# An eight-core gated cross-attention kernel: the experts' low weights split between GpSimd and VectorE, and one reciprocal per softmax sum

## The chip, the cores and the metric

The kernel runs on all 8 cores of one Trainium2 chip, one launch, each core working on its own 256 of 2,048 tokens. The time is device microseconds of the slowest core. The engines are called PE (TensorE), PEld (its weight loads), DVE (VectorE), ACT (ScalarE), POOL (GpSimd) and SP (the queue that issues DMAs).

## What is computed

Four steps, each added to the tokens through a gate. Cut to what matters here:

```python
def reference(x, ctx, g_xattn, g_ffn, ...):
    x = x + tanh(g_xattn[0]) * attention0(layernorm(x), ctx)   # 16 heads of 16, distance bias
    x = x + tanh(g_ffn[0])   * mx_linear(layernorm(x))          # operands rounded to fp6 blocks
    x = x + tanh(g_xattn[1]) * attention1(layernorm(x), ctx)   # 16 heads of 64
    x = x + tanh(g_ffn[1])   * experts(layernorm(x))            # 8 experts, top 2, GELU
    return x

attn = softmax(q @ k.T * scale + bias); out = attn @ v          # exp(s - max) / sum of exp
h = gelu(tokens @ w1[e]); out_e = h @ w2[e]                     # w1, w2 of every expert
```

Both attentions are over 1,601 keys. The products of the experts and the scores are made of float16 pairs: a number is its float16 value (high) plus the float16 value of what is left (low), and three products stand for one.

## The kernel before, in words

Each engine has its own program, written in order by hand; semaphores tie them together. Within an engine nothing overtakes.

**The two attentions** go through head groups one after the other (`attention(l)` in every engine's program). The first (l = 0) has 4 iterations of 4 heads and 26 units each; the second (l = 1) has 8 iterations `n` of 2 heads and 13 units `u`, one unit for each tile of 128 keys. In a unit PE makes scores (`score`), ACT takes their exponential into a ring of 8 banks `PB` (line 648), and PE multiplies it with the values two units later (`weigh`, line 1386). Between these, PE makes for the next iteration the scores of which DVE takes the largest (`chunk`, DVE line 888), and in iterations 1 to 5 of the second attention it projects keys, values and queries for the iteration after next (the fills, `keys1`, `values1`, `queries1`, with DVE's low halves on line 869). Iterations 0, 6 and 7 have no fills.

**The sum of the exponentials.** In the first attention the values have a column of ones, so `OO` holds the sums. In the second, POOL adds the exponentials of tiles 2 to 12 one after the other into `ACC` (line 520; each addition waits for the one before, through `p_added`); DVE starts each sum with tiles 0 and 1 (`begin_sum`, line 945), and makes all additions of iteration 7 itself (`add_last`, line 973). `denominators` of iteration n stands at unit `den_at` of iteration n + 1 (4 and 3): it waits for all 11 additions, and one matmul with ones (line 1400) spreads the sum over 64 rows and 256 columns of bank 7. DVE takes the reciprocal in four pieces of 64 columns, one per unit (line 911), then `divide` multiplies `OO` with `REC` (line 918), and PE's `output` at `out_at` multiplies with the output weights; DVE adds that to the tokens (line 936).

**The experts' weights.** For expert e, iteration e of the second attention: ACT makes the high half of 1,024 columns (`expert_high`, line 658) at units 5 and 9, DVE makes the low half (`expert_low`, line 960) of both in units 11 and 12. The next expert's weights are loaded by SP into the same place `S` once both low halves are made (`e_low`). Expert 6 belongs to iteration 6; expert 7 has its own place, its high halves are made at units 10 and 12 of iteration 6 and its low halves at units 0 and 1 of iteration 7. The experts' products wait for all of them.

**`keep_clock`** (line 1162) issues matmuls whose result nobody reads, where PE would idle.

## Time and profile before

| what | us |
|---|---|
| median of 3 runs (lowest, highest) | 414.59 (413.18, 416.9) |
| the profiled execution | 413.28 |
| its span on the slowest core (core 0) | 411.5 |
| spans of the other cores | 408.8 to 411.3 |
| second attention, iterations 0 to 7, from exponential to exponential | 15.68, 26.20, then 25.39 four times, 19.12, 15.03 |

The span is from a core's first to its last instruction; 1.8 us of the execution lie outside it. A row of a timeline is: start, length, engine, line, operation, out<-in, shape, count, and in brackets how long the engine had been idle before and who ended that. A row of stretches gives, for each engine, its busy time and its instructions in brackets, then the granted share of TensorE's clock (1.00 is full, 0.50 is half). Ends of matmuls are modelled, so a little more busy time than real is shown for PE.

### The profile page before, as it was taken

The page shows a single profiled execution, that of the slowest core. Times are in us where ns is not written, and L with a number is a line of the kernel's source. Part 1 is how long each engine was busy: PE and PEld are TensorE (multiplying, and loading weights), DVE is VectorE, ACT ScalarE, POOL GpSimd, SP SyncE. Part 2 cuts the span into 40 slices and gives each one's busy share as a digit, 9 for nine tenths or more (in the row PEclk, how much of TensorE's full clock was granted, in tenths as well). Part 3 has the DMA queues.
Part 4 walks back from the last instruction along what each step waited for, and adds up shares of the span by engine and source line. Part 5 has one row for each costly group of instructions (what it writes and reads, how often), then busy time and mean ns, then how long its engine had stood idle before and what let it go on. Part 6 is the DMA issues. An engine that isn't in the chain of part 4 may idle for free.

```text
span 411.5 us, 14265 instructions; the slowest of 8 cores (408.8 to 411.5 us)
## 1 busy us (share of the span) xinstructions
PE 382.5 (93%) x6180; PEld 285.6 (69%) x6180; DVE 316.8 (77%) x607; ACT 253.1 (62%) x477; POOL 166.3 (40%) x162
## 2 busy tenths in 40 slices
PE   5999899998989998889999999999999987999997
PEld 5477665545444586467888788887888756688886
DVE  4779795999936677978978888798897989747443
ACT  2572777686598545876757667586775575225442
POOL 2160220069950400349764764648646693000000
PEclk9699999999999999999999999999999999999999
DMA  6838232231000103110313103131021410000000
GB/s 183 190 70 192 58 109 100 78 106 56 2 3 3 41 2 88 56 42 2 104 41 105 41 4 103 44 104 41 12 95 43 141 65 2 2 2 2 1 2 28
DMA packets 14704, 24.29 MB, mean 59 GB/s; under 512 B 1275, under 2 KB 9852, under 8 KB 14628
## 3 DMA queue, kind: packets, MB, share of 16 engines
q1 hardware_dynamic: 14225, 23.09, 20.1%
q8 instruction: 49, 0.80, 0.8%
q10 hardware_dynamic: 416, 0.28, 0.3%
q14 instruction: 14, 0.11, 0.1%
HBM read 17.37 MB, written 0.26 MB: 43 GB/s over the span
## 4 chain that ended last, share of the span: by engine, by line
PE 57%; DVE 29%; issue 6%; ACT 5%; DMA 2%; POOL 0%; SPq 0%; ACTq 0%; DVEq 0%; POOLq 0%
PE bank L1156 46%; DVE MX L888 12%; PE bank L1386 8%; DVE R L869 3%; DVE REC L911 3%; ACT PB L648 3%; DMA U<-ctx_t 2%; PE bank L1162 2%; DVE U L960 1%; DVE WQ L960 1%; DVE ACC L945 1%; DVE ACC L973 1%; DVE W1H L960 1%; DVE U L869 1%; PE bank L1180 1%
## 5 line engine op out<-in xcount | busy, mean ns | idle before, releaser
L888 DVE TENSOR_REDUCE MX<-bank 128x1 f32<-128x400 f32 (+1 forms) x256 | 132.1, 562 | 33.5 <-PE bank L1156 32.9
L648 ACT ACTIVATE PB<-bank 128x512 f32<-128x512 f32 (+1 forms) x208 | 120.6, 595 | 46.8 <-PE bank L1156 44.3
L520 POOL TENSOR_TENSOR ACC<-ACC,PB 128x512 f32<-128x512 f32 (+1 forms) x77 | 107.0, 1390 | 60.1 <-DVE ACC L945 32.0
L1156 PE MATMUL bank<-U 109*32 109x128 f16 (+4 forms) x1304 | 74.7, 300 | 6.9 <-ACT PB L648 2.7
L1156 PEld LDWEIGHTS bank<-U 109*32 109x32 f16 x1304 | 34.9, 96 | 36.0 <-ACT PB L648 17.8
L1386 PE MATMUL bank<-PB,U 128*32 128x256 f32 (+2 forms) x520 | 49.3, 380 | 0.2 <-ACT PB L648 0.2
L1386 PE MATMUL bank<-PB,R 128*64 128x256 f32 (+1 forms) x312 | 41.7, 380 | 0.0
L1156 PE MATMUL bank<-QA,R 128*64 128x256 f16 x312 | 39.7, 273 | 0.8 <-ACT PB L648 0.5
L1156 PE MATMUL bank<-QB,R 128*64 128x256 f16 x312 | 39.6, 272 | 0.0
L1156 PE MATMUL bank<-W1H,CTH 128*64 128x128 f16 (+2 forms) x338 | 36.7, 219 | 0.0
L1156 PE MATMUL bank<-W1L,CTH 128*64 128x128 f16 (+2 forms) x338 | 36.7, 219 | 0.0
L1156 PE MATMUL bank<-W1H,CTL 128*64 128x128 f16 (+2 forms) x338 | 36.7, 219 | 0.0
L869 DVE SCALAR_TENSOR_TENSOR R<-bank,R 64x400 f16<-64x400 f32 (+1 forms) x48 | 27.6, 576 | 7.8 <-ACT R L582 6.7
L1156 PE MATMUL bank<-R,QA 128*64 128x400 f16 (+3 forms) x176 | 30.6, 337 | 2.5 <-DVE QA L880 1.0
L911 DVE RECIPROCAL REC<-bank 128x64 f32<-128x64 f32 x48 | 24.9, 537 | 9.7 <-PE bank L1156 8.6
L582 ACT ACTIVATE R<-bank 64x400 f16<-64x400 f32 (+1 forms) x48 | 23.9, 499 | 6.7 <-PE bank L1156 6.1
L763 ACT ACTIVATE PB<-bank 128x512 f32<-128x512 f32 (+1 forms) x32 | 17.0, 603 | 17.7 <-PE bank L1156 17.7
L1386 PEld LDWEIGHTS bank<-PB,R 128*64 128x64 f32 (+1 forms) x312 | 23.9, 137 | 5.4 <-ACT PB L648 0.3
L1386 PEld LDWEIGHTS bank<-PB,U 128*32 128x32 f32 (+2 forms) x520 | 22.2, 115 | 6.4 <-ACT PB L648 1.1
L599 ACT ACTIVATE R<-bank 128x512 f32<-128x512 f32 (+1 forms) x24 | 12.1, 514 | 23.0 <-PE bank L1156 23.0
L1156 PEld LDWEIGHTS bank<-W1H,CTH 128*64 128x64 f16 (+2 forms) x338 | 23.9, 107 | 1.2 <-issue 0.8
L1156 PEld LDWEIGHTS bank<-W1L,CTH 128*64 128x64 f16 (+2 forms) x338 | 23.7, 107 | 0.9
(189 smaller groups left out, 774.2 us busy)
## 6 DMA issues: line engine op xcount, KB each, us to landing
S<-w SPq DMA_DIRECT2D x14, 512.0 KB, 4.7
R<-R SPq DMA_DIRECT2D x12, 200.1 KB, 3.1
U<-W1H SPq DMA_DIRECT2D x6, 200.1 KB, 4.5
U<-ctx_t SPq DMA_DIRECT2D x3, 400.0 KB, 9.2
R<-wk SPq DMA_DIRECT2D x2, 512.0 KB, 4.1
R<-wv SPq DMA_DIRECT2D x2, 512.0 KB, 3.6
WQ<-wq SPq DMA_DIRECT2D x2, 512.0 KB, 3.7
WO<-wo SPq DMA_DIRECT2D x2, 512.0 KB, 4.1
```

Of the source, the lines that this page charges most:

```text
L520: nc.gpsimd.tensor_tensor(out=ACC[0:kr, n % 2, :], in0=ACC[0:kr, n % 2, :], in1=PB[0:kr, s % PR, :], op=ALU.add).then_inc(p_added, 1)
L582: nc.scalar.activation(KAB[s][rows, 0, j, c0:c0 + w], bank[rows, 0:w], ACT.Copy, scale=1 / WSCALE).then_inc(kv_hi, 1)
L599: nc.scalar.activation(V1[p % RING][0:kr, t0:t1, :], bank[0:kr, 0:(t1 - t0) * P].rearrange("p (t c) -> p t c", c=P), ACT.Copy, scale=1 / W ...
L648: nc.scalar.activation(PB[0:kr, s % PR, :], SBANK[s % 2][0:kr, :], ACT.Exp, scale=L.scale).then_inc(exp_done[l], 1)
L763: nc.scalar.activation(to[:, half], BANK[i % 4][:, :], ACT.Gelu, scale=1 / WSCALE).then_inc(done, 1)
L869: nc.vector.scalar_tensor_tensor(out=KAB[s][rows, 1, j, c0:c0 + w], in0=bank[rows, 0:w], scalar=1 / WSCALE, in1=KAB[s][rows, 0, j, c0:c0 + ...
L888: nc.vector.tensor_reduce(MX[:, i, qt, ch:ch + 1], MBANK[l][c % len(MBANK[l])][:, 0:w], axis=AX.X, op=ALU.max).then_inc(mx_reduced[l], 1)
L911: nc.vector.reciprocal(REC[:, at], EBANK[:, at]).then_inc(rec_done[l], 1)
L960: nc.vector.scalar_tensor_tensor(out=EW[e][1][:, half], in0=estage[e][:, half], scalar=WSCALE, in1=EW[e][0][:, half], op0=ALU.mult, op1=AL ...
L1156: last = mm(o[at:to], lhs[:, at:to], rhs, **flags)
L1162: mm(bank[:, 0:P], IDF[:, :], IDF[:, :], start=True, stop=True)
L1386: last = mm(OBANK[rows, 0:TC], v, PB[0:kr, s % PR, TC * j:TC * j + TC], start=t == 0, stop=t == KT - 1)
```

## The change

Three edits:

1. The low half of the first 1,024 columns of each expert moves from DVE to POOL. It is made in 4 pieces of 256 columns, each a scaling in place and a subtraction, after the additions of tiles 8, 9, 10 and 11 of that iteration. Expert 7's four pieces stand behind the last addition of iteration 6. DVE keeps the second 1,024 columns, at unit 12 (expert 7: unit 1 of iteration 7).
2. The sums are made as columns: `denominators` uses the data as weights and ones (or one column per head of `SEL`) as the moving operand, so that 8 columns (first attention) or 4 (second) hold all sums. DVE takes one reciprocal of these columns. Two units after `den_at`, a new step of PE, `spread`, multiplies the reciprocals, repeated over a head's rows, with the identity; this fills bank 7 with a factor for each element. `divide` reads it from there, one unit later, at unit 7 (first attention; it was 8) or 6 (second; it was 7).
3. At the end of each attention `spread` stands between the two groups of values (first) or behind 4 `keep_clock` matmuls (second), and the later counts of `keep_clock` go from (7, 3) to (5, 1).

```diff
+        POOL_SLOTS = (8, 9, 10, 11)
-        WARM_START, WARM_OUT, WARM_NORM, WARM_HIGH = 13, (7, 3), 16, 3
+        WARM_START, WARM_SPREAD, WARM_OUT, WARM_NORM, WARM_HIGH = 13, 4, (5, 1), 16, 3
...
+            def expert_low_piece(e, b):
+                at = slice(256 * b, 256 * b + 256)
+                if b == 0:
+                    pool.wait_ge(e_high, 2 * e + 1)
+                nc.gpsimd.tensor_scalar(estage[e][:, at], estage[e][:, at], WSCALE, 0.0, ALU.mult, ALU.add).then_inc(e_scaled, 1)
+                pool.wait_ge(e_scaled, WHALF // 256 * e + b + 1)
+                low = nc.gpsimd.tensor_tensor(out=EW[e][1][:, at], in0=estage[e][:, at], in1=EW[e][0][:, at], op=ALU.subtract)
+                if b == WHALF // 256 - 1:
+                    low.then_inc(e_low, 1)
...
+                    if t in POOL_SLOTS:
+                        expert_low_piece(n, POOL_SLOTS.index(t))
+            for b in range(WHALF // 256):
+                expert_low_piece(NEXP - 1, b)
             inverse_root(3)
...
-                nc.vector.reciprocal(REC[:, at], EBANK[:, at]).then_inc(rec_done[l], 1)
+            def reciprocals(l, n):
+                L = LS[l]
+                dve.wait_ge(den_done[l], n + 1)
+                nc.vector.reciprocal(REC[:, 0:NT * L.heads], EBANK[:, 0:NT * L.heads]).then_inc(rec_done[l], 1)
...
-                last = nc.vector.tensor_tensor(OO[:, 1, at], OO[:, 0, at], REC[:, at], ALU.mult)
+                last = nc.vector.tensor_tensor(OO[:, 1, at], EBANK[:, at], OO[:, 0, at], ALU.mult)
...
-                        if l == 1 and u in split_slots(n)[1]:
-                            expert_low(n, split_slots(n)[1].index(u))
+                        if l == 1 and u == split_slots(n)[1][1]:
+                            expert_low(n, 1)
...
-                    last = tiled(32, EBANK[:, 0:TC], SEL[:, :], OO[:, 0, :], start=True, stop=True)
+                    for qt in range(NT):
+                        at = L0.heads * qt
+                        last = tiled(WIDE0, EBANK[:, at:at + L0.heads], OO[:, 0, P * qt:P * qt + P], SEL[:, 0:P:L0.slot], start=True, stop=True)
...
-                        last = mm(EBANK[64 * j:64 * j + 64, 0:TC], ONES[:, 0:64], ACC[:, n % 2, TC * j:TC * j + TC],
-                                  start=True, stop=True)
+                    for qt in range(NT):
+                        for j in range(2):
+                            at, cols = L1.heads * qt + j, TC * j + P * qt
+                            last = tiled(64, EBANK[:, at:at + 1], ACC[:, n % 2, cols:cols + P], ONES[:, 0:1], start=True, stop=True)
...
+            def spread(l, n):
+                L = LS[l]
+                pe.wait_ge(rec_done[l], n + 1)
+                for qt in range(NT):
+                    for i in range(L.heads):
+                        rows, at = slice(L.slot * i, L.slot * i + L.slot), L.heads * qt + i
+                        last = mm(EBANK[rows, P * qt:P * qt + P], REC[:, at:at + 1].broadcast_to([P, L.slot]), IDF[:, :], start=True, stop=True)
+                last.then_inc(rec_spread[l], 1)
```

The order on POOL, in the iteration of expert 6, before: `ACC<-ACC,PB` are the additions, and the last row of 65 rows is tile 12, whose end the denominators wait for.

```order
L520 TENSOR_TENSOR ACC<-ACC,PB 128x512 [waits acc_begun,exp_done1]
L520 TENSOR_TENSOR ACC<-ACC,PB 128x512 [waits p_added,exp_done1] x9
L520 TENSOR_TENSOR ACC<-ACC,PB 65x512 [waits p_added,exp_done1]
L434 TENSOR_TENSOR RS<-VE,ROOT 128x2 [waits var_ready]
L96 UNCONDITIONAL_BRANCH
```

The same place after the change: `S<-S` is a piece's scaling, `W1H<-S,W1H` its subtraction (expert 6's weights lie in W1H, expert 7's in W1L).

```order
L535 TENSOR_TENSOR ACC<-ACC,PB 128x512 [waits acc_begun,exp_done1]
L535 TENSOR_TENSOR ACC<-ACC,PB 128x512 [waits p_added,exp_done1] x6
L520 TENSOR_SCALAR S<-S 128x256 [waits e_high]
L522 TENSOR_TENSOR W1H<-S,W1H 128x256 [waits e_scaled]
L535 TENSOR_TENSOR ACC<-ACC,PB 128x512 [waits p_added,exp_done1]
...
L520 TENSOR_SCALAR S<-S 128x256
L522 TENSOR_TENSOR W1H<-S,W1H 128x256 [waits e_scaled]
L535 TENSOR_TENSOR ACC<-ACC,PB 65x512 [waits p_added,exp_done1]
L520 TENSOR_SCALAR U<-U 128x256 [waits e_high]
L522 TENSOR_TENSOR W1L<-U,W1L 128x256 [waits e_scaled]
```

All four pieces stand ahead of the addition of tile 12, and expert 7's four behind it.

The order on PE from unit 3 of an iteration of the second attention (with fills), before: L1400 are the denominators of the iteration before, `R,QA` a chunk, `PB,U` values, `QA,U` and `QB,U` scores.

```order
L1400 MATMUL bank<-ACC,ONES 64x256 [waits p_added,x_added1]
L1400 MATMUL bank<-ACC,ONES 64x256
L1156 MATMUL bank<-R,QA 64x400 [waits mx_reduced1]
L1156 MATMUL bank<-R,QA 64x400
L1386 MATMUL bank<-PB,U 64x256 [waits kv_vout,osb_done1,exp_done1]
```

After the change, from the same unit on; the scores and fills of units 4 and 5 stand where rows are left out.

```order
L1172 MATMUL bank<-ONES,ACC 64x1 [waits p_added,x_added1]
L1172 MATMUL bank<-ONES,ACC 64x1 x7
L1172 MATMUL bank<-R,QA 64x400 [waits mx_reduced1]
L1172 MATMUL bank<-R,QA 64x400
...
L1430 MATMUL bank<-IDF,REC 64x128 [waits rec_done1]
L1430 MATMUL bank<-IDF,REC 64x128 x3
L1172 MATMUL bank<-R,QA 64x400 [waits mx_reduced1]
```

The denominators stay where they were and wait for the same semaphore, as 8 narrow matmuls in place of 2 wide ones; four matmuls of 128 columns are added two units later.

## Rows read from the trace of the kernel before

**Rows 1.** The page: busy time of each engine; the chain that ended last.

```profile
PE 382.5 (93%) x6180; PEld 285.6 (69%) x6180; DVE 316.8 (77%) x607; ACT 253.1 (62%) x477; POOL 166.3 (40%) x162
...
PE 57%; DVE 29%; issue 6%; ACT 5%; DMA 2%; POOL 0%; SPq 0%; ACTq 0%; DVEq 0%; POOLq 0%
```

**Rows 2.** Stretches: iterations 0, 3, 6 and 7 of the second attention.

```profile
177.38:193.06 15.68, 14.22 (x182) 10.38 (x180) 12.51 (x22) 11.58 (x22) 9.94 (x8) 1.00 0.00 1
...
244.65:270.04 25.39, 25.27 (x418) 21.19 (x416) 21.68 (x37) 17.77 (x36) 14.99 (x12) 1.00 0.20 60
320.81:339.93 19.12, 17.68 (x212) 12.56 (x210) 16.43 (x27) 12.36 (x21) 15.02 (x12) 1.00 0.34 111
339.93:354.96 15.03, 11.90 (x156) 9.46 (x154) 13.92 (x20) 6.99 (x15) 3.39 (x2) 1.00 0.01 2
```

**Rows 3.** POOL's timeline: its additions in iterations 0, 5 (end) and 6.

```profile
182.11 17.00 POOL L520 TENSOR_TENSOR ACC<-ACC,PB 128x512 f32<-128x512 f32 x11 [5.79 <-DVE ACC L945]
...
319.33 3.69 POOL L520 TENSOR_TENSOR ACC<-ACC,PB 128x512 f32<-128x512 f32 x2 [0.73 <-ACT PB L648]
325.69 17.78 POOL L520 TENSOR_TENSOR ACC<-ACC,PB 128x512 f32<-128x512 f32 x11 [2.66 <-DVE ACC L945]
```

**Rows 4.** PE's timeline around the denominators of iterations 0 and 6.

```profile
199.92 0.63 PE L1400 MATMUL bank<-ACC,ONES 128*64 128x256 f32 x4
...
341.53 0.28 PE L1156 MATMUL bank<-QB,R 128*64 128x256 f16 x2
343.61 0.65 PE L1400 MATMUL bank<-ACC,ONES 128*64 128x256 f32 x4 [1.81 <-POOL ACC L520]
```

**Rows 5.** Who PE waited for: total us, times, longest.

```profile
PE bank L1400 <- POOL ACC L520: 1.8, 1, 1.8
...
PE bank L1156 <- DVE OO L918: 1.6, 2, 1.3
```

**Rows 6.** POOL's timeline: scaling, first of two pieces, four pieces apart.

```profile
94.43 0.41 POOL L472 TENSOR_SCALAR R<-R 128x256 f32<-128x256 f32 x1
...
98.96 0.40 POOL L472 TENSOR_SCALAR R<-R 128x256 f32<-128x256 f32 x1
```

**Rows 7.** Tile ACC: POOL's additions, ns least/median/most, first and last start.

```profile
L520 POOL TENSOR_TENSOR ACC<-ACC,PB x77: 1263/1272/2072, 182.1 to 341.4; 128x512 f32<-128x512 f32 x70, 65x512 f32<-65x512 f32 x7
```

**Rows 8.** Line 960, DVE's low weights, in the same columns.

```profile
L960 DVE SCALAR_TENSOR_TENSOR U<-S,U x10: 2156/2289/2298, 190.8 to 294.2; 128x1024 f16<-128x1024 f32 x10
...
L960 DVE SCALAR_TENSOR_TENSOR W1H<-S,W1H x2: 1412/1852/2291, 336.5 to 337.8; 128x1024 f16<-128x1024 f32 x2
```

**Rows 9.** ACT's timeline: the high half of expert 6's weights.

```profile
328.93 1.06 ACT L658 ACTIVATE W1H<-S 128x1024 f16<-128x1024 f32 x1 [1.02 <-DMA S<-w]
```

**Rows 10.** Tile S: DMAs from issue to landing.

```profile
DMA to landing us min/median/max: 3.4/4.7/6.6
```

**Rows 11.** Groups by form: reciprocals; count, us in total, mean ns.

```profile
L911 DVE RECIPROCAL REC<-bank 128x64 f32<-128x64 f32 x48 | 24.9, 537 | 9.7 <-PE bank L1156 8.6 <-PE bank L1400 0.8
L808 DVE RECIPROCAL BS<-BS 128x16 f32<-128x16 f32 x2 | 0.5, 254 | 0.1
```

**Rows 12.** PE's timeline: matmuls of few columns, and `keep_clock`.

```profile
366.71 0.45 PE L1156 MATMUL bank<-RTP,Z 128*128 128x8 f16 x12
...
357.00 1.83 PE L1162 MATMUL bank<-IDF 128*128 128x128 f32 x14
```

**Rows 13.** PE's timeline in the first attention: chunks of iterations 1 and 2.

```profile
76.36 0.72 PE L1156 MATMUL bank<-U 109*32 109x400 f16 x8 [0.48 <-DVE MX L888]
...
100.06 0.41 PE L1156 MATMUL bank<-U 109*32 109x400 f16 x8 [0.56 <-issue]
...
102.11 0.72 PE L1156 MATMUL bank<-U 109*32 109x400 f16 x8 [0.26 <-DVE MX L888]
```

**Rows 14.** Stretches of core 6, where its PE waited in iteration 7.

```profile
338.58:341.99 3.41, 1.60 (x24) 1.11 (x22) 3.41 (x2) 2.05 (x5) 2.91 (x2) 1.00 0.01 2
341.99:345.40 3.41, 3.41 (x24) 2.67 (x22) 3.31 (x6) 0.06 (x1) 0.00 (x0) 0.50 0.00 0
```

More of the change, by code:

```diff
@@ L38 @@
 PR = 8
-RECS = 4
 LAG = 2
+WIDE0 = 32
 HIGH, LOW, AGAIN, MAXROW = 0, 32, 64, 96
@@ L64, in __init__ @@
         self.den_at = den_at
+        self.spread_at = den_at + 2
         self.out_at = out_at
@@ L126, in program @@
         OO = sb("OO", [P, 2, TC], F32)
-        REC = sb("REC", [P, TC], F32)
+        REC = sb("REC", [P, 2 * 4], F32)
         ACC = sb("ACC", [P, 2, 512], F32)
@@ L249, in program @@
         osb_done, den_done, rec_done, on_done = both("osb_done"), both("den_done"), both("rec_done"), both("on_done")
+        rec_spread = both("rec_spread")
         wo_done, x_added = both("wo_done"), both("x_added")
@@ L252, in program @@
         lg_done, top_done, e_in, e_out, ge_ready = (sem(n) for n in ("lg_done", "top_done", "e_in", "e_out", "ge_ready"))
+        e_scaled = sem("e_scaled")
         e_high, e_low, xh_ready, xl_ready = sem("e_high"), sem("e_low"), sem("xh_ready"), sem("xl_ready")
@@ L904, in negate_max @@
                 nc.vector.tensor_reduce(cols, maxima, axis=AX.X, op=ALU.max, negate=True).then_inc(m_neg[l], 1)
-            def reciprocal_piece(l, n, i):
-                if i == 0:
-                    dve.wait_ge(den_done[l], n + 1)
-                w = TC // RECS
-                at = slice(w * i, w * i + w)
-                nc.vector.reciprocal(REC[:, at], EBANK[:, at]).then_inc(rec_done[l], 1)
+            def reciprocals(l, n):
+                L = LS[l]
+                dve.wait_ge(den_done[l], n + 1)
+                nc.vector.reciprocal(REC[:, 0:NT * L.heads], EBANK[:, 0:NT * L.heads]).then_inc(rec_done[l], 1)
             def divide(l, n, tile=None):
                 at = slice(0, TC) if tile is None else slice(P * tile, P * tile + P)
-                dve.wait_ge(rec_done[l], RECS * (n + 1) if tile is None else RECS * n + RECS // NT * (tile + 1))
+                dve.wait_ge(rec_spread[l], n + 1)
                 dve.wait_ge(osb_done[l], n + 1)
-                last = nc.vector.tensor_tensor(OO[:, 1, at], OO[:, 0, at], REC[:, at], ALU.mult)
+                last = nc.vector.tensor_tensor(OO[:, 1, at], EBANK[:, at], OO[:, 0, at], ALU.mult)
                 if l == 0:
@@ L995, in attention @@
                             add_last(u - 1)
-                        if n and L.den_at <= u < L.den_at + RECS:
-                            reciprocal_piece(l, n - 1, u - L.den_at)
-                        if n and u == L.den_at + RECS:
+                        if n and u == L.den_at:
+                            reciprocals(l, n - 1)
+                        if n and u == L.spread_at + 1:
                             divide(l, n - 1)
@@ L1018, in attention @@
                     add_last(KT - 1)
+                reciprocals(l, L.iters - 1)
                 for i in range(NT):
-                    for c in range(RECS // NT):
-                        reciprocal_piece(l, L.iters - 1, RECS // NT * i + c)
                     divide(l, L.iters - 1, i)
@@ L1395, in denominators @@
                     pe.wait_ge(osb_done[l], n + 1)
-                    last = tiled(32, EBANK[:, 0:TC], SEL[:, :], OO[:, 0, :], start=True, stop=True)
+                    for qt in range(NT):
+                        at = L0.heads * qt
+                        last = tiled(WIDE0, EBANK[:, at:at + L0.heads], OO[:, 0, P * qt:P * qt + P], SEL[:, 0:P:L0.slot], start=True, stop=True)
                 else:
                     pe.wait_ge(*((d_added, ADDS) if n == L1.iters - 1 else (p_added, ADDS * (n + 1))))
-                    for j in range(2):
-                        last = mm(EBANK[64 * j:64 * j + 64, 0:TC], ONES[:, 0:64], ACC[:, n % 2, TC * j:TC * j + TC],
-                                  start=True, stop=True)
+                    for qt in range(NT):
+                        for j in range(2):
+                            at, cols = L1.heads * qt + j, TC * j + P * qt
+                            last = tiled(64, EBANK[:, at:at + 1], ACC[:, n % 2, cols:cols + P], ONES[:, 0:1], start=True, stop=True)
                 last.then_inc(den_done[l], 1)
+            def spread(l, n):
[6 more added lines that the diff above has]
+                last.then_inc(rec_spread[l], 1)
             def output(l, n):
@@ L1429, in attention @@
                             denominators(l, n - 1)
+                        if n and u == L.spread_at:
+                            spread(l, n - 1)
                         if n and u == L.out_at:
@@ L1467, in attention @@
                     pe.wait_ge(kv_lo, 2 * NCH)
-                    for i in range(2):
-                        values1(0, i)
+                    values1(0, 0)
+                    spread(0, L.iters - 1)
+                    values1(0, 1)
+                else:
+                    keep_clock(BANK[0], WARM_SPREAD)
+                    spread(1, L.iters - 1)
                 output(l, L.iters - 1)
```

## Prediction, made before the changed kernel had run

> **What bounds the kernel now.** I read the page first, then the stretches by iteration, then POOL's timeline and the waits.
>
> The page makes DVE tempting: 29% of the chain that ended last is DVE's [rows 1], and the change takes work from DVE. The stretches correct this. In iterations 2 to 5 of the second attention, 25.39 us each, PE is busy 25.27 us [rows 2]. DVE is on the chain there since PE runs level with it, yet hardly any time of PE's is free: a lighter DVE gives back what PE waits, some tenths of a us, and each matmul added costs its time. Iterations 0 and 6 have no fills and are short, 15.68 and 19.12 us [rows 2]. There another engine counts. POOL makes its 11 additions without a stop, 17.00 us from 182.11 and 17.78 us from 325.69 [rows 3], and PE waits for their end in unit 3 of the next iteration. After iteration 0 they end at 199.11 and PE asks at 199.92 without a wait; after iteration 6 they end at 343.47 and PE stands from about 341.6 to 343.61 [rows 4, 5]. So POOL, busy for 40% of the span on average [rows 1], is level with the end in one of these two places and behind it in the other. The change puts its four pieces just there, ahead of the last addition.
>
> **The change part by part.** The sum is against the profiled execution, 413.28 us (span 411.5, 1.8 outside). It lies 1.3 us under the median of the runs, 414.59.
>
> *A piece on POOL.* The pieces that POOL makes in the first attention have the same form: four take 98.96 − 94.43 = 4.53 us, 1.13 each [rows 6]. That is the upper price. Between two additions POOL now loses a hand-over, since each waits for the one before: 17.00 us less nine additions at 1.27 and two at 2.07 [rows 3, 7] leaves 1.4 us for ten. A piece in between hides that, so I take 1.0 per piece, 4.0 per iteration; lower end 3.5.
>
> *Less contention.* DVE's low weights take 1.41 to 2.30 us [rows 8], POOL's additions 1.27 us in the middle and 2.07 at most [rows 7], and the long ones stand where both meet. One of DVE's two goes, so one of POOL's stays short: −0.8.
>
> *End of iteration 0.* 199.11 + 4.0 − 0.8 = 202.3 for the last addition, against 199.92 when PE asks now: PE loses 2.4 us (2.0 to 3.3). DVE's saving there (one instruction of 2.2 us at the end of iteration 0) only brings PE earlier to a wait that ends when POOL ends. From there on PE has no free time to make it up. **+2.4.**
>
> *Iterations 1 to 4.* The denominators become 8 matmuls of one column, which the profile shows as two instructions each, as all of float32 here. Nearest row: 12 matmuls of 8 columns in 0.45 us including the last one's way through the array [rows 12], about 0.025 each, so 0.4 us; the row before takes 0.63 by the same measure [rows 4]: no difference taken. The other end is 16 at 0.11, the pace of `keep_clock` (14 instructions, the last one's way taken off the 1.83 us) [rows 12]: +1.4. `spread` adds 4 matmuls of 128 columns, 8 instructions at that pace with two side by side on their own columns: 0.44 us; one by one 0.9. With a new wait on PE I take 0.5 per iteration. Behind that wait stand PE's chunk and values, but the reciprocal is ready: DVE makes it at unit 3, PE asks at unit 5. The reciprocal itself is bounded by 0.25 us (16 columns) and 0.54 (64) [rows 11], below the first I suppose. What DVE gives back is at least the 0.12 us that PE is not busy [rows 2], and I take 0.3, since ends of matmuls are modelled. +0.2 per iteration, four of them: **+0.8** (−0.8 to +4). In these iterations POOL has 10.4 us free of 25.39 [rows 2], which covers the 4.0 of the pieces; without that cover each would lose what iteration 0 loses.
>
> *From iteration 5 to the sum of iteration 6.* In iteration 5 POOL's last addition ends at 319.33 + 3.69 = 323.02 [rows 3]. Its waits take in part of the pieces; I let it end at 325.0, and so iteration 6's additions begin at 325.0 in place of 325.69. They then take 17.78 + 4.0, with as much contention as before (two low weights of DVE in place of three or four, but two of DVE's own sums now fall in): 346.8. The next load adds to this. SP reloads `S` only when POOL's fourth piece is done, some 1.3 us later than DVE's low weights end now; already ACT waits 1.02 us for that load at 328.93 [rows 9], after the longest landing of 6.6 us [rows 10]. ACT's next exponentials come 1.3 us later, and the addition of tile 6 begins when its exponential is there, not at 325.0 + 4 × 1.41. I take half a us for that: 347.3 against 343.6. **+3.7** (+1.5 to +5).
>
> *Iteration 7.* DVE's late division at 350 costs PE 1.6 us in two waits now [rows 5], 1.5 of it here; one reciprocal and an earlier division remove that: −1.5. `spread` +0.5. New is expert 7's low half on POOL while DVE makes the sums: if each of eight sums loses 0.3 us, DVE falls behind PE by 0.8 in the end. **−0.2** (−1.2 to +2).
>
> A place to weigh the Trainium skill. Rows 8 and 7 show both engines longer by some 0.8 us where they meet, which read as shared bandwidth makes the eight sums lose the 0.3 us each that stand above. By the Trainium skill, page "SBUF — State Buffer", section "Who interferes with whom", a DVE instruction with two inputs in SBUF and a GpSimd instruction that reads SBUF hold the shared port for a whole instruction and the other stands still. By that rule a sum would wait for a whole step of a piece, 0.5 us on average (1.13 for two steps, rows 6), 4 us in eight sums; the time would come out near 422. The median of 1.27 us of additions beside DVE's work on banks agrees with the part that instructions with one input in SBUF lose nothing.
>
> *First attention.* PE stops three times behind DVE's four reciprocals, 0.48 + 0.56 + 0.26 us [rows 13]; that goes, and as these gaps are counted from modelled ends, up to 2.5 by the starts. `spread` adds 0.5 in three iterations, part of it beside waits for ACT, and 0.2 at the end. **−0.5** (−2.0 to +1.0).
>
> *End of the second attention.* Reciprocals leave the chain (four pieces of 0.54), `keep_clock` 4 + 5 in place of 7, `spread` and its wait come in, and both divisions stand behind it. **+0.3** (−0.5 to +0.8).
>
> Sum: −0.5 + 2.4 + 0.8 + 3.7 − 0.2 + 0.3 = +6.5, so 419.8 us, 1.6% over the profiled execution. What comes after the second attention does not change: expert 7's pieces end some 10 us before the experts' products need them.
>
> **The rivals.**
>
> *POOL is not last (not slower).* If PE comes later than POOL at both places, or the pieces take the place of hand-overs and waits almost wholly, the two losses go. The point is 0.8 us at iteration 0, the distance of 199.11 to 199.92 [rows 3, 4]. Then: −0.5 in the first attention, +0.8 in iterations 1 to 4, −0.6 since iteration 6's sum starts earlier, −1.0 in iteration 7, +0.3: 412.3 us. For it: POOL's average of 40% [rows 1]. Against: no idle time at all in these 17.00 and 17.78 us.
>
> *DVE is the true bound (faster).* 24.9 us of reciprocals [rows 11] less 2.4, and eight low weights of 2.24 us: 40 us off DVE's 316.8. If 29% of the chain shrinks in that proportion, 15 us go; 12 times 0.5 for `spread` come: 404. Against: 25.27 of 25.39.
>
> *The clock falls.* In the run before, core 6's PE was busy only 1.60 us of 3.41 around the same wait, and its granted clock then stood at 0.50, 1.2 GHz, for 3.41 us [rows 14]. PE would now wait some 3 us after iteration 0 and some 6 after iteration 6, so this could come on more cores. Half the clock for 3.41 us costs at most 1.7 us of matmuls each time; 1.2 each gives 422.2. The Trainium skill, page "TensorE: Matmul & The Clock Gate", Part 1, says that gaps in the stream of matmuls bring the lower clock back and that work releases it; core 6 agrees; core 0 kept 1.00 through a wait of the same length [rows 2].
>
> **How the numbers follow.** My forecast, POOL's pieces ahead of the last addition, 416.5 to 421.5: 0.49. The clock on top of it, 421 to 425: 0.20. POOL not last: 0.24. DVE the bound: 0.07. About 1% can be told from no change for this kernel. The first is slower in 0.44 and within 1% in 0.05, the second slower, the third mostly within 1% (0.21), the last faster: 0.10 faster, 0.26 the same, 0.64 slower. The range from 412.5 to 425 leaves the fourth case and the edges out.
>
> **What would show it.** Right: POOL's timeline shows additions and pieces without idle time in iterations 0 and 6, the denominators wait for POOL twice, about 3 us and 5 to 6 us; iterations 2 to 4 keep 25.4 to 25.8 us with PE as busy as now; ACT waits 2 us or more for expert 6's load. Wrong: PE asks for the sums later than POOL ends; iterations 2 to 4 fall to 24.5 us or below; or the wait is there and the time is given back elsewhere.

## The result, and the profile after the change

| what | before | after |
|---|---|---|
| median (lowest, highest), us | 414.59 (413.18, 416.9) | 432.47 (424.27, 471.0) |
| the profiled execution, us | 413.28 | 424.27 |
| span of the slowest core (of the others), us | 411.5 (408.8 to 411.3) | 422.5 (417.4 to 422.2) |
| mean granted clock by core | 0.992 to 0.996 | 0.972 to 0.988 |

Three of the five runs after the change were disturbed, as single runs of the other versions are too; every ratio here, with its 95% interval in brackets, compares undisturbed runs alone (424.27 and 425.3 of this kernel), and a time that stands behind "Measured" is the median of all runs. The ratio to the kernel before is 1.0253 [1.0218, 1.0288]: slower, by 9.0 to 11.9 us. The prediction was 419.8, slower by 6.5.

The page after, which answers to [rows 1]:

```profile
PE 386.2 (91%) x6436; PEld 295.4 (70%) x6436; DVE 281.1 (67%) x563; ACT 253.9 (60%) x477; POOL 198.7 (47%) x226
...
PE 66%; DVE 11%; POOL 8%; ACT 5%; issue 5%; DMA 4%; SPq 0%; ACTq 0%; POOLq 0%; DVEq 0%
```

DVE lost 36 us of work and POOL gained 32. Hardly anything of DVE's 36 us shows in the time. POOL, which had 0% of the chain, now has 8%. Where this happened is seen in the stretches of the slowest core (core 5), iterations 0, 1, 3, 6 and 7 of the second attention, to be read against [rows 2] and, for iteration 1, against 26.20 us:

```profile
176.94:192.62 15.68, 14.22 (x182) 10.37 (x180) 12.38 (x21) 11.57 (x21) 10.09 (x8) 1.00 0.01 2
192.62:223.04 30.42, 27.14 (x437) 22.66 (x435) 17.82 (x32) 17.87 (x35) 24.06 (x27) 0.94 0.17 50
248.34:273.64 25.30, 25.30 (x438) 22.24 (x436) 17.72 (x32) 17.89 (x35) 19.01 (x19) 1.00 0.21 60
324.24:345.71 21.47, 17.93 (x232) 13.69 (x230) 13.08 (x22) 12.35 (x21) 17.55 (x18) 1.00 0.33 99
345.71:365.21 19.50, 13.81 (x176) 11.18 (x174) 10.90 (x15) 7.00 (x14) 11.73 (x15) 0.82 0.01 2
```

Iterations 2 to 5 are 25.30 us, 0.09 shorter than before, with PE busy throughout: the bound there was PE. Within the second attention all the loss stands in iterations 1, 6 and 7: 4.2, 2.4 and 4.5 us. In two of these the granted clock is below 1.00. POOL's timeline of the same two places, against [rows 3] (the row at 200.96 holds the last addition of iteration 0 and the first two of iteration 1; of iteration 6 the first and last rows):

```profile
181.67 9.73 POOL L535 TENSOR_TENSOR ACC<-ACC,PB 128x512 f32<-128x512 f32 x7 [5.79 <-DVE ACC L962]
191.37 1.38 POOL L520 TENSOR_SCALAR S<-S 128x256 f32<-128x256 f32 x1
192.84 0.68 POOL L522 TENSOR_TENSOR U<-S,U 128x256 f16<-128x256 f32 x1
...
199.41 0.85 POOL L520 TENSOR_SCALAR S<-S 128x256 f32<-128x256 f32 x1
200.34 0.67 POOL L522 TENSOR_TENSOR U<-S,U 128x256 f16<-128x256 f32 x1
200.96 3.89 POOL L535 TENSOR_TENSOR ACC<-ACC,PB 65x512 f32<-65x512 f32 x3
```

```profile
329.18 5.50 POOL L535 TENSOR_TENSOR ACC<-ACC,PB 128x512 f32<-128x512 f32 x4 [0.70 <-DVE ACC L962]
336.93 4.10 POOL L535 TENSOR_TENSOR ACC<-ACC,PB 128x512 f32<-128x512 f32 x3 [2.25 <-ACT PB L667]
...
351.87 1.26 POOL L535 TENSOR_TENSOR ACC<-ACC,PB 65x512 f32<-65x512 f32 x1
```

Additions and pieces follow each other without a gap in iteration 0, as forecast, and the last addition ends about 202.2 (forecast 202.3; counted from the iteration's first exponential, which comes 0.44 us earlier here than in [rows 2], it is 25.3 us and the forecast 24.9). In iteration 6 there is a gap of 2.25 us that I had put at half a us: POOL waits for an exponential, since ACT stands still for expert 6's weights. This gap is on four cores of eight, 0.5 to 2.4 us long. ACT's row, against [rows 9], and the landing times of tile S, against [rows 10]:

```profile
335.31 1.06 ACT L677 ACTIVATE W1H<-S 128x1024 f16<-128x1024 f32 x1 [3.31 <-DMA S<-w]
```

```profile
DMA to landing us min/median/max: 4.3/5.6/7.6
```

PE at the denominators of iterations 0, 5 and 6, against [rows 4], and its waits, against [rows 5]:

```profile
202.27 0.63 PE L1172 MATMUL bank<-ONES,ACC 128*64 128x1 f32 x16 [3.28 <-POOL ACC L535]
...
328.62 0.63 PE L1172 MATMUL bank<-ONES,ACC 128*64 128x1 f32 x16 [0.96 <-POOL ACC L535]
...
353.27 1.02 PE L1172 MATMUL bank<-ONES,ACC 128*64 128x1 f32 x16 [5.68 <-POOL ACC L535]
```

```profile
PE bank L1172 <- POOL ACC L535: 9.9, 3, 5.7
```

The 1.8 us of before became 9.9, in three waits and not in the two that were forecast: PE also waits 0.96 us for the sum of iteration 5. The last of these rows is longer than the others though it is the same work, 1.02 us against 0.63. The stretches around the waits tell why, against [rows 14]:

```profile
203.17:206.58 3.41, 3.41 (x24) 2.14 (x22) 2.36 (x5) 0.60 (x1) 1.93 (x3) 0.50 0.98 301
346.53:349.94 3.41, 1.06 (x18) 0.71 (x14) 3.04 (x3) 1.74 (x4) 3.33 (x4) 1.00 0.00 0
349.94:353.35 3.41, 0.07 (x2) 0.11 (x4) 0.00 (x0) 0.00 (x0) 3.33 (x5) 0.50 0.01 2
353.35:356.77 3.42, 3.42 (x34) 2.70 (x36) 0.83 (x2) 0.00 (x0) 3.17 (x6) 0.50 0.02 5
```

After PE had stood, the clock was 0.50 (1.2 GHz), here for 3.41 us behind the first wait, and for 6.83 us from within the second wait to 3.4 us behind it. Before the change one core of eight had one such stretch here; now all eight have one behind the second wait, and seven of eight behind the first.

### The profile page after: what moved, and what is told of

The parts are those of the page before. It is cut to its first block, busy times and chain, and to the rows that moved or that the text cites. A ratio compares the mean times of both kernels' runs of the same rounds, so it can differ in the third digit from the quotient of the medians.

```text
span 422.5 us, 14797 instructions; the slowest of 8 cores (417.4 to 422.5 us)
## 1 busy us (share of the span) xinstructions
PE 386.2 (91%) x6436; PEld 295.4 (70%) x6436; DVE 281.1 (67%) x563; ACT 253.9 (60%) x477; POOL 198.7 (47%) x226
## 4 chain that ended last, share of the span: by engine, by line
PE 66%; DVE 11%; POOL 8%; ACT 5%; issue 5%; DMA 4%; SPq 0%; ACTq 0%; POOLq 0%; DVEq 0%
PE bank L1172 51%; PE bank L1402 11%; DVE MX L907 7%; POOL ACC L535 5%; ACT PB L667 3%; DMA S<-w 2%; DMA U<-ctx_t 2%; POOL S L520 2%; PE bank L1178 2%; PE bank L1430 1%; POOL W1H L522 1%; PE bank L1196 1%; ACT U L641 1%; ACT ACC L560 1%; POOL U L522 0%
## 5 line engine op out<-in xcount | busy, mean ns | idle before, releaser
L535 POOL TENSOR_TENSOR ACC<-ACC,PB 128x512 f32<-128x512 f32 (+1 forms) x77 | 103.0, 1338 | 40.0 <-DVE ACC L962 19.8
L1172 PE MATMUL bank<-U 109*32 109x128 f16 (+4 forms) x1304 | 73.8, 300 | 5.5 <-ACT PB L667 2.6
L1402 PE MATMUL bank<-PB,R 128*64 128x256 f32 (+1 forms) x312 | 43.4, 392 | 0.0
L1172 PE MATMUL bank<-QA,R 128*64 128x256 f16 x312 | 40.7, 277 | 2.4 <-ACT PB L667 2.1
L1172 PE MATMUL bank<-QB,R 128*64 128x256 f16 x312 | 40.5, 276 | 0.0
L465 POOL TENSOR_SCALAR U<-ACC 96x512 f16<-96x512 f32 x6 | 3.8, 635 | 51.3 <-ACT ACC L560 51.2
L1172 PEld LDWEIGHTS bank<-W1H,CTH 128*64 128x64 f16 (+2 forms) x338 | 25.7, 107 | 1.2 <-issue 0.6
L1172 PEld LDWEIGHTS bank<-W1L,CTH 128*64 128x64 f16 (+2 forms) x338 | 25.6, 107 | 0.9
L1172 PEld LDWEIGHTS bank<-QA,R 128*64 128x64 f16 x312 | 21.3, 112 | 6.6 <-ACT PB L667 2.8
```

The costliest lines, as they stand in the source:

```text
L535: nc.gpsimd.tensor_tensor(out=ACC[0:kr, n % 2, :], in0=ACC[0:kr, n % 2, :], in1=PB[0:kr, s % PR, :], op=ALU.add).then_inc(p_added, 1)
L1172: last = mm(o[at:to], lhs[:, at:to], rhs, **flags)
L1402: last = mm(OBANK[rows, 0:TC], v, PB[0:kr, s % PR, TC * j:TC * j + TC], start=t == 0, stop=t == KT - 1)
```

## The experiments

Theory: the pieces cost because they stand ahead of an addition that PE waits for (iterations 0 and 6) and ahead of a load that ACT waits for (expert 6's), and the clock that falls in these waits costs more on top. Rivals: the pieces cost by contention for SBUF wherever they stand; the columns and the spread cost; the clock is a detail. For most runs the changed kernel got a list of the experts whose half is made on POOL:

```diff
+        ON_POOL = (...)
...
-                    if t in POOL_SLOTS:
+                    if n in ON_POOL and t in POOL_SLOTS:
                         expert_low_piece(n, POOL_SLOTS.index(t))
...
-                        if l == 1 and u == split_slots(n)[1][1]:
-                            expert_low(n, 1)
+                        if l == 1 and u in split_slots(n)[1]:
+                            i = split_slots(n)[1].index(u)
+                            if i or n not in ON_POOL:
+                                expert_low(n, i)
```

**The two halves of the change apart.** Columns without pieces:

```diff
+        ON_POOL = ()
```

> One part alone: the sums as columns with one reciprocal and the spreading matmuls stay, all low weights of the experts go back to VectorE at both units. If GpSimd's pieces are what costs (my theory), the waits of 3.3 and 5.7 us for GpSimd's sums are gone and the kernel is no slower than the one before: 410 to 414 us, ratio 0.985 to 1.00, with the first attention about 2 us shorter. If the spreading matmuls and the narrow sums on TensorE are what costs (rival), it stays near the changed kernel: 420 us or more, ratio over 1.015.

Measured: 0.9971 [0.9949, 0.9994], 413.35 us. And the kernel before with the pieces, its reciprocals as they were (`expert_low_piece` as in the change, left out here):

```diff
+                    if t in POOL_SLOTS:
+                        expert_low_piece(n, POOL_SLOTS.index(t))
+            for b in range(WHALF // 256):
+                expert_low_piece(NEXP - 1, b)
...
-                        if l == 1 and u in split_slots(n)[1]:
-                            expert_low(n, split_slots(n)[1].index(u))
+                        if l == 1 and u == split_slots(n)[1][1]:
+                            expert_low(n, 1)
```

> The other part alone: the kernel before, with the first half of each expert's low weights on GpSimd in four pieces; sums, reciprocals and division as before. My theory: the waits after iterations 0 and 6 are there in full, ratio 1.02 to 1.03, 422 to 427 us, and VectorE's late division costs iteration 7 as before. Rival (columns cost): within 1% of the kernel before, 411 to 418 us.

Measured: 1.0252 [1.0223, 1.0282], 424.9 us. The pieces are the whole loss; against the columns alone the changed kernel pays 0.0282 of 414.6, 11.7 us, for them.

**Which pieces.** Experts 1 to 5 alone on POOL:

```diff
+        ON_POOL = (1, 2, 3, 4, 5)
```

> The changed kernel with GpSimd's pieces for experts 1 to 5 alone; experts 0, 6 and 7 are split by VectorE as before. My theory: no wait for the sum of iteration 0; the pieces of 1 to 4 are hidden by GpSimd's 10 us of free time, 25.3 us per iteration; those of expert 5 still hold up the load of expert 6's weights, so ScalarE waits about 3 us for it in iteration 6: 412 to 417 us, ratio 0.995 to 1.01. Rival (pieces cost by contention wherever they stand): 1 us or more in each of five iterations, 418 us or more.

Measured: 1.001 [0.9988, 1.0032], 415.07 us: 20 of the 32 pieces cost 1.6 us over the columns alone. In the profile the loss stands in iteration 6 (19.7 to 21.5 us by core, 19.05 with the columns alone), where PE waits 0.96 us for the sum of iteration 5 on all cores and expert 5's fourth piece delays expert 6's load on some. Expert 0 alone:

```diff
+        ON_POOL = (0,)
```

> Only expert 0's low half is on GpSimd (four pieces ahead of the last addition of iteration 0); all others are on VectorE, the columns stay. Theory (a piece costs where the denominators wait for the last addition): iteration 1 stays as long as in the changed kernel, about 30.4 us by the exponentials in place of 25.9 with no piece at all (2.8 us later sum, 1.4 us of half clock), and nothing else moves: 413.35 + 4.2 = 417.5 us, 1.005 to 1.011 of the time before. Rival (a piece costs by contention with VectorE, wherever it stands): an eighth of the 11 us that all pieces cost, 414.7 us, at most 1.004.

Measured: 1.0067 [1.0022, 1.0111], 418.04 us, 4.0 us over the columns alone for four pieces, and iteration 1 at 30.40 us on the slowest core, as expected, while iterations 2 to 7 are no longer than without pieces (iteration 7 takes 14.30 us, as the clock stayed at 1.00 there). The interval of the ratio would still leave room for the rival's 1.004; the place of the loss in the profile does not.

```profile
194.69:225.09 30.40, 27.13 (x437) 22.83 (x435) 19.43 (x33) 17.86 (x36) 22.11 (x22) 0.94 0.17 50
345.35:359.65 14.30, 12.36 (x176) 9.78 (x174) 12.92 (x17) 6.99 (x14) 3.46 (x2) 1.00 0.01 2
```

**The clock.** The changed kernel with `keep_clock` ahead of the two waits, so that PE has matmuls without use to work on until POOL has come:

```diff
                 else:
+                    keep_clock(EBANK, {0: 14, 6: 26}.get(n, 0))
                     pe.wait_ge(*((d_added, ADDS) if n == L1.iters - 1 else (p_added, ADDS * (n + 1))))
```

> The changed kernel, and TensorE issues matmuls that nobody reads while it waits for the sums of iterations 0 and 6 (14 and 26 of 128 columns, about 3 and 5.8 us). If the half clock behind the two waits costs 1.4 and 1 us (my reading of the profile), the granted clock stays at 1.00 there and the kernel is 2 to 3 us faster than the changed one: 420 to 422.5 us, ratio 1.015 to 1.019. If iteration 7 is bound by ScalarE and VectorE anyway, only 1 to 1.5 us come back; if the clock costs nothing, none.

Measured: 1.0156 [1.0131, 1.0181], 420.6 us: 4.0 us back, more than expected, with the late sums where they were. At the second place these matmuls last 0.2 to 0.6 us longer than the wait, so a little of the gain is lost again. Iterations 1 and 7 of its slowest core:

```profile
191.18:219.95 28.77, 28.77 (x465) 25.03 (x463) 17.73 (x32) 17.87 (x36) 24.10 (x27) 1.00 0.18 53
342.78:360.86 18.08, 18.08 (x228) 15.56 (x226) 11.41 (x15) 6.99 (x14) 12.50 (x15) 1.00 0.00 1
```

All eight cores have these lengths within 0.02 us. In the changed kernel iteration 1 takes 28.74 us on the one core whose clock kept 1.00, 30.42 to 30.45 on six cores that had 3.41 us at 0.50, and 31.58 on the one with 6.83 us. So half the clock costs 1.7 us, or 2.8, at the first place; at the second iteration 7 is 19.5 to 21.1 us in place of 18.08, 1.4 to 3.0 us more.

**The late load.** I took the sum of iteration 6 to be so late because of expert 6's load, and put expert 5 back on DVE, which frees `S` in time:

```diff
+        ON_POOL = (0, 1, 2, 3, 4, 6, 7)
```

> As the changed kernel, but expert 5's low half is back on VectorE, so that expert 6's weights are loaded as early as before. Theory (the sum of iteration 6 was later than predicted since expert 6's load waits for expert 5's fourth piece, and ScalarE and with it the exponentials wait for the load): ScalarE's wait for the load falls from 3.3 to about 1 us, the wait of the denominators after iteration 6 from 5.7 to 2 to 3.5 us, and 2 to 4 us go: 420.5 to 422.5 us, 1.012 to 1.020. Rival (the four pieces of iteration 6 themselves cost that, the load is hidden): the wait stays above 5 us and the time at 424 or more, 1.022 to 1.029.

Measured: 1.0234 [1.0213, 1.0256], 423.6 us. This theory fell by its larger part. ACT's wait went back to 1.09 us and iteration 6 to 19.06 us, but PE's wait did not get shorter:

```profile
331.52 1.06 ACT L678 ACTIVATE W1H<-S 128x1024 f16<-128x1024 f32 x1 [1.09 <-DMA S<-w]
```

```profile
350.22 1.02 PE L1175 MATMUL bank<-ONES,ACC 128*64 128x1 f32 x16 [5.96 <-POOL ACC L536]
```

```profile
328.20 9.76 POOL L536 TENSOR_TENSOR ACC<-ACC,PB 128x512 f32<-128x512 f32 x7 [2.66 <-DVE ACC L963]
...
343.62 1.39 POOL L521 TENSOR_SCALAR S<-S 128x256 f32<-128x256 f32 x1
345.09 0.98 POOL L523 TENSOR_TENSOR W1H<-S,W1H 128x256 f16<-128x256 f32 x1
346.04 1.70 POOL L536 TENSOR_TENSOR ACC<-ACC,PB 128x512 f32<-128x512 f32 x1
...
348.82 1.26 POOL L536 TENSOR_TENSOR ACC<-ACC,PB 65x512 f32<-65x512 f32 x1
```

POOL's stretch from the first addition to the end of the last is 350.08 − 328.20 = 21.88 us against 17.78 [rows 3]: the four pieces cost 4.1 us, and 1.8 + 4.1 is the wait of 6.0. What the late load costs has to be read by core. Iteration 6 of the changed kernel takes 19.7 us on five cores and 20.9 to 21.7 on three, against 19.05 here. On all eight PE waits 0.96 us for the sum of iteration 5 (the row at 328.62): expert 5's pieces stand ahead of that sum too, and iteration 6, which has no fills, asks for it early. On the five nothing else comes on top, and nothing is gained by taking it away: the sum of iteration 6 ends at the same place, 26.8 us after the iteration's first exponential (27.1 on one), and PE only waits longer for it (5.96 us on seven cores here, 5.3 to 5.7 there). On the three, the slowest core among them, the load is late enough that PE waits 1.0 to 1.7 us for exponentials and the sum ends at 28.3 to 29.1 us; in this run it ends at 26.7 to 27.2 on all cores. So the load does put the sum off, on three cores of eight; the wait doesn't shorten because PE comes later there too. Between the two ratios it is 0.8 us, within their intervals; in the profiles, four cores had 6.83 us at half the clock in iteration 1 here and one in the changed kernel, which may hide a part of it.

**The same work behind the sum.** As the run above, but each expert's four pieces stand behind the last addition:

```diff
-                    if n in ON_POOL and t in POOL_SLOTS:
-                        expert_low_piece(n, POOL_SLOTS.index(t))
+                    if n in ON_POOL and t == KT - 1:
+                        for b in range(WHALF // 256):
+                            expert_low_piece(n, b)
```

> As the run above (expert 5 on VectorE), but the four pieces of each expert stand behind the last addition of its iteration on GpSimd in place of between additions 8 to 11. GpSimd does the same work. Theory (only the place ahead of the last addition costs): no wait of the denominators over 2.5 us, iteration 1 back at 25.9 us, the time within 1.5 us of the version with no piece on GpSimd (413.35): 412.8 to 415, 0.995 to 1.002. Rival (GpSimd's work beside VectorE's is what costs, by the shared path to SBUF): most of the 11 us stay, 420 us or more, 1.013 or above.

Measured: 0.9992 [0.9971, 1.0014], 414.11 us. The same instructions, moved, give back 10 us. One expectation missed: iteration 1 takes 26.7 to 29.3 us, not 25.9 (29.1 to 29.3 on the four cores where the clock fell in it). PE doesn't wait for the sum there; expert 1's load now waits for expert 0's last piece, and ACT for the load:

```profile
209.37 1.06 ACT L679 ACTIVATE U<-S 128x1024 f16<-128x1024 f32 x1 [5.44 <-DMA S<-w]
```

What this costs is given back at the other end. POOL's 11 additions of iteration 6, alone now, take 0.8 us less than before (DVE makes two low weights in and behind that iteration in place of four), and iteration 7 takes 13.2 us on every core.

```profile
328.14 17.00 POOL L536 TENSOR_TENSOR ACC<-ACC,PB 128x512 f32<-128x512 f32 x11 [2.67 <-DVE ACC L964]
```

**The columns by place.** Columns in the first attention only (the second as before the change):

```diff
+        def cols(l, n):
+            return l == 0
...
-                        if n and u == L.den_at:
+                        if n and not cols(l, n - 1) and L.den_at <= u < L.den_at + RECS:
+                            reciprocal_piece(l, n - 1, u - L.den_at)
+                        if n and cols(l, n - 1) and u == L.den_at:
                             reciprocals(l, n - 1)
...
```

> No piece on GpSimd; sums as columns with one reciprocal and the spread in the first attention only, the second attention as before with its four reciprocals, late division and keep_clock counts (7, 3). Theory from the profiles (the columns gain some 2 us in the first attention, where PE waited for VectorE's chunk maxima behind four reciprocals, gain 0.6 us in all in iterations 1 to 6 of the second, and lose 1.4 us in iteration 7 and behind it): 412 to 413 us, 0.993 to 0.998. Rival (the columns gain in the iterations with fills, where PE is the bound): no gain in the first attention by itself, 414 to 415 us, 0.999 to 1.002.

Measured: 0.9971 [0.9952, 0.999], 412.98 us: the whole gain of the columns is in the first attention. With the columns everywhere the second attention gains 0.09 us in each of four iterations and 0.3 in iteration 1, and loses more at the end: 15.7 us in iteration 7 against 15.03, with the clock at 0.50 for a time on seven cores, and 0.75 us behind it. The next run keeps the columns in all iterations but the last of the second attention, and holds the clock at the denominators after iteration 6:

```diff
+            return l == 0 or n < NEXP - 1
...
+                    keep_clock(EBANK, {6: 14}.get(n, 0))
                     pe.wait_ge(*((d_added, ADDS) if n == L1.iters - 1 else (p_added, ADDS * (n + 1))))
...
-        WARM_START, WARM_SPREAD, WARM_OUT, WARM_NORM, WARM_HIGH = 13, 4, (5, 1), 16, 3
+        WARM_START, WARM_SPREAD, WARM_OUT, WARM_NORM, WARM_HIGH = 13, 4, (7, 3), 16, 3
```

> No piece on GpSimd. Columns in all iterations but the last of the second attention, which ends as before (keep_clock 7 and 3), and 14 keep_clock matmuls ahead of the wait of the denominators after iteration 6. Theory (without a piece the columns still lose 1.4 us in iteration 7 to a clock that falls on most cores at that wait, and 0.75 us at the end): iteration 7 at 14.3 us in place of 15.7, the end at 56.5 in place of 57.3: 411.2 us, 0.988 to 0.995. Rival (the 1.4 us are the wait for GpSimd's sum, not the clock): iteration 7 stays at 15.7 us or grows by the 14 matmuls, 412.6 us or more, 0.995 or above.

Measured: 0.9959 [0.9938, 0.998], 412.01 us: the time lies between the two expectations, the ratio just inside the rival's range. The end is 56.53 us again, 0.75 less, as the theory had it. Iteration 7 takes 15.40 us on all cores though the clock kept 1.00, not the 14.3 expected; with the columns alone it was 15.7 on six of the seven cores where the clock fell, 17.33 on the seventh, and 14.31 on the core that kept it. I had filled the wait with too much, as PE's timeline shows:

```profile
340.88 3.39 PE L1208 MATMUL bank<-IDF 128*128 128x128 f32 x28
344.20 0.63 PE L1202 MATMUL bank<-ONES,ACC 128*64 128x1 f32 x16
```

14 matmuls are 28 instructions and 3.3 us, in a place where PE waits 1.9 us without them; the denominators then wait for nothing but PE. A smaller count was not tried.

**A version that beats both.** Columns, and the pieces of experts 6 and 7 alone on POOL, behind the last addition of iteration 6, where no load waits for them:

```diff
+        ON_POOL = (6, 7)
...
+                    if n in ON_POOL and t == KT - 1:
+                        for b in range(WHALF // 256):
+                            expert_low_piece(n, b)
```

> Columns as in the changed kernel; only the low halves of experts 6 and 7 are on GpSimd, all eight pieces behind the last addition of iteration 6; expert 0 to 5 on VectorE. No load waits for these pieces, since expert 7 has its own place. Theory (a piece costs only ahead of an addition that PE waits for, or ahead of a load that ScalarE waits for): nothing is delayed, GpSimd's sum of iteration 6 gets 0.8 us shorter since one of VectorE's low weights no longer meets it, iteration 7 takes 13.2 us as in the run with expert 5 on VectorE and the pieces behind, the end 0.3 us more: 413.35 - 2.4 + 0.3 = 411.2 us, 0.988 to 0.995. Rival (pieces beside VectorE's sums of iteration 7 cost a whole step of waiting each, the shared path): iteration 7 at 16 to 19 us, 414 us or more, 0.998 or above.

Measured: 0.9928 [0.991, 0.9947], 410.95 us. Iterations 6 and 7 of its slowest core, against [rows 2], and what POOL and DVE do there:

```profile
318.74:337.80 19.06, 17.91 (x232) 13.22 (x230) 12.67 (x23) 12.36 (x22) 14.96 (x12) 1.00 0.35 112
337.80:351.00 13.20, 12.14 (x177) 10.42 (x175) 11.81 (x15) 6.99 (x14) 12.55 (x14) 1.00 0.01 2
```

```profile
340.56 0.84 POOL L521 TENSOR_SCALAR S<-S 128x256 f32<-128x256 f32 x1
341.48 0.98 POOL L523 TENSOR_TENSOR W1H<-S,W1H 128x256 f16<-128x256 f32 x1
```

```profile
L992 DVE TENSOR_TENSOR ACC<-ACC,PB 128x512 f32<-128x512 f32 x10 | 8.4, 842 | 1.0 <-ACT PB L669 0.4
```

DVE's sums beside the pieces take 0.84 us in place of 0.69; ten of them lose 1.5 us, and PE waits 0.5 us for the last. With the end of the second attention as before the change, and then that of the first as well (the code that follows `cols`, and the counts (7, 3), as in the runs above, are left out):

```diff
+            return l == 0 or n < NEXP - 1
```

> As the run above, and the last iteration of the second attention ends as before the change: wide denominators, reciprocals in four pieces, no spread, keep_clock 7 and 3. Theory (at this end the spread with its wait and both divisions behind it cost more than the reciprocals did): the stretch behind the first exponential of iteration 7's end falls from 57.3 to 57.6 us back to 56.5 to 56.9 us, 410.5 us, 0.985 to 0.993. Rival (the 0.75 us come from elsewhere behind the attention): no difference to the run above.

```diff
+            return n < LS[l].iters - 1
```

> As the run above, and the last iteration of the first attention also ends as before the change, without the spread between the two groups of values. Theory (the stretch from iteration 3 to the second attention is 60.74 us before and 61.1 to 62.5 us with columns): 60.74 us again, 0.4 to 1.7 us less by core, 409.7 us, 0.983 to 0.992. Rival (the longer stretch is what the first attention's earlier end merely meets, a wait for something that comes at a fixed time): the gain of iterations 1 and 2 is given back in the same measure and the time stays at 410.5.

Measured: 0.9907 [0.9885, 0.993], 410.68 us, and 0.99 [0.9879, 0.9921], 410.44 us. The end is 56.85 us as expected. The stretch between the attentions is 60.8 to 62.1 us in the last run against 61.2 to 62.5, partly as expected; in the time the two steps are within their intervals. The last is 1.0% faster than the kernel before, with an interval that leaves no change out.

## Why the prediction fell short, by its own steps

The direction was right, and so was the main mechanism, POOL's pieces ahead of a sum that PE waits for; the time was short by 4.5 us. The step that failed most is the clock, which stood at nothing in the sum and cost 4.0 us. The second is the stretch from iteration 5 to the sum of iteration 6, whose terms were mis-sized on the cores that set the time.

**The clock was a rival at 0.20 and should have been in the sum.** I wrote 422.2 for it, 1.2 us for each of two places, and gave it a small chance since core 0 had kept its clock through a wait of 1.8 us. The waits forecast were three to six us, and behind waits that long the clock stood at 0.50 on seven cores of eight at the first place and on all eight at the second, and cost 1.4 to 3.0 us a place where I had 1.2. Keeping the clock gave 4.0 us back, and the kernel then takes 420.6 us, near the 419.8 that I had without it. That it comes so near is in part luck, since misses of both signs cancel: iterations 2 to 5 cost 1.2 us less than forecast, and iterations 6 and 7 on the slowest core 2.1 us more. By the Trainium skill, page "TensorE: Matmul & The Clock Gate", Part 1, gaps in the stream of matmuls bring the lower clock back; the run with `keep_clock` agrees, with 1.00 and 28.77 us on all cores where six of eight had 30.4.

**From iteration 5 to the sum of iteration 6** I had +3.7, and −0.2 for iteration 7. Counted from iteration 6's first exponential, the sum ended at 22.65 us before; after the change it ends 4.1 us later on four cores, 4.5 on one, and 5.7 to 6.4 on three, the slowest among them, beyond the +5 that I had as the upper end. With the clock kept, iterations 6 and 7 together take 3.6 us more on the cores where the load lands early and 5.6 on the slowest. Three terms were mis-sized. The additions did not begin earlier (I took 0.7 off): they begin when DVE has started the sum, 4.94 us after the iteration's first exponential, and 4.88 before, as the releaser in [rows 3] says. The late load was not half a us everywhere: it opens no gap in POOL's row on four cores, the half us on one, and 1.7 to 2.4 us on three. And PE's wait for the sum of iteration 5 stood at nothing, as I let POOL's 10.4 us of free time cover the pieces there: that sum did end 2 us later, as forecast, but PE asks for it early in iteration 6 and waits 0.96 us. On the cores where the load lands early, the later sum of iteration 6 hides this wait.

**The 0.8 us of contention** that I took off POOL's additions of iteration 0 are real only where no piece stands between them: with the pieces behind the sum they take 16.18 us against 17.00 [rows 3].

```profile
181.83 16.18 POOL L536 TENSOR_TENSOR ACC<-ACC,PB 128x512 f32<-128x512 f32 x11 [5.80 <-DVE ACC L964]
```

With the pieces between them the stretch grew by 3.55 us, to 20.55, where I had 3.2. Between additions the pieces meet DVE's low weight themselves: a scaling that takes 0.40 us takes 1.38 (191.37). By the Trainium skill, page "SBUF — State Buffer", section "Who interferes with whom", the one stands still for the other's whole instruction. Here the trace agrees: that scaling began while DVE's low weight ran, which ended at 192.49, and ended at 192.75.

```profile
190.34 2.15 DVE L977 SCALAR_TENSOR_TENSOR U<-S,U 128x1024 f16<-128x1024 f32 x1
```

For the sums of iteration 7 I had 0.3 us each. In the changed kernel only the first few stand beside POOL's work, since DVE waits for PE while most of expert 7's pieces are made. In the run with experts 6 and 7 on POOL, ten sums lose 0.15 us each on average, so the 0.5 us each that I had worked out by the rule of the Trainium skill did not come; DVE's start of that sum, beside POOL's last addition and first scaling, took 1.75 us in place of 0.69. I also read [rows 5] wrongly: of PE's 1.6 us for the late division 1.3 stand in iteration 7 and not 1.5, the rest in iteration 6.

**Iteration 0**, +2.4: iteration 1 takes 28.74 us where the clock stayed, against 26.20: +2.5. Two small misses cancel in it: the sum came 0.36 us later than forecast, and iteration 1 itself got 0.28 us shorter, as with the columns alone (25.92). **Iterations 1 to 4**, +0.8: four times −0.09 (in the stretches of iterations 2 to 5), so the spread costs less than DVE's relief gives back, and the denominators' 16 narrow instructions take the 0.63 us that the wide ones took.

**The first attention**, −0.5: iterations 1 and 2 are 2.3 us shorter, since PE's stops at chunks [rows 13] are gone, and 0.4 to 1.7 us come back between the attentions, where the clock stood at 0.50 on some cores. By the ratio of the run with these columns alone it is −1.2. **The end of the second**, +0.3: 57.28 against 56.53, +0.75. PE stands there, or fills the time with `keep_clock`, for the new chain of one reciprocal, the spread and two divisions, where four pieces of reciprocal and two divisions stood.

**The rivals.** "POOL is not last" fell with the 3.28 and 5.68 us of waits. "DVE is the true bound" fell with iterations 2 to 5: 36 us of DVE's work went, and 0.09 us of each iteration.

## What to carry to other kernels

A chain of an engine that is busy for 40% of the time on average can still be level with the end in one iteration; work put into such a chain is paid there, and the same work behind the chain's last link was nearly free here (0.9992 against 0.9971 without it). Before moving work onto a buffer's last reader, follow the load that waits for the buffer to the engine that waits for the load. A predicted wait of PE of several us needs the price of the clock behind it in the sum, not among the rivals: 1.4 to 3.0 us a place here.

## What the runs showed of the hardware that was not expected

The clock's price depends on the core: behind the same wait one core kept 1.00, six had 3.41 us at 0.50 and one 6.83, which is 28.74, 30.4 and 31.58 us for the same iteration. Filling two waits of 3.3 and 5.7 us with matmuls gave 4.0 us back; filling one of 1.9 us with 3.3 us of them gave 0.3 (15.40 against 15.7). The length of a wait alone does not settle whether the clock falls: PE waited 1.9 us for the sum of iteration 6 both with the columns alone and with expert 0 alone on POOL, and in the profiled executions the clock fell to 0.50 on seven cores of eight in the first (iteration 7 at 15.7 us on most) and on none in the second (14.30 us on all). What else decides was not tried.

DVE's low weight of 1,024 columns took 2.16 to 2.30 us for experts 0 to 4 in the kernel before [rows 8]; after it the shortest take 1.69:

```profile
L977 DVE SCALAR_TENSOR_TENSOR U<-S,U x5: 1693/1699/2155, 190.3 to 295.6; 128x1024 f16<-128x1024 f32 x5
```

What sets the 1.69 us was not tried by itself.
